# A graph layer on one core: the low parts of two more adjacency half tiles by a VectorE subtraction

**Profile.** The page is one execution under the profiler, slowest core; times in us unless marked ns, Lnnn a source line. Parts: engine busy times, 40 slices in busy tenths (PEclk is TensorE's granted clock), DMA queues, the critical chain, the costliest instruction groups (busy, mean ns, idle before and its releaser), DMA issues.

```text
span 123.5 us, 3459 instructions
## 1 busy us (share of the span) xinstructions
PE 109.6 (89%) x1415; PEld 89.7 (73%) x1415; DVE 99.5 (81%) x190; ACT 62.7 (51%) x224; POOL 7.3 (6%) x30
## 2 busy tenths in 40 slices
PE   3949998999999999999999999999999999998200
PEld 3747775888888898788878887888788888586100
DVE  0969997989999999999999999999970587112690
ACT  4778989989924793571280640913707451200000
POOL 7300750000000000000000000000000000000000
PEclk9985999999999999999999999999999999999955
DMA  3999252699930018000000000000000000000197
GB/s 94 351 361 372 75 132 48 135 332 396 392 115 0 0 18 327 5 0 5 0 0 0 5 3 5 0 0 5 3 5 0 3 0 5 5 0 5 44 363 273
DMA packets 6379, 11.99 MB, mean 97 GB/s; under 512 B 453, under 2 KB 1093, under 8 KB 6362
## 3 DMA queue, kind: packets, MB, share of 16 engines
q1 hardware_dynamic: 6170, 11.17, 26.1%
q0 software_dynamic: 192, 0.59, 1.9%
HBM read 9.66 MB, written 2.10 MB: 95 GB/s over the span
## 4 chain that ended last, share of the span: by engine, by line
PE 78%; DMA 9%; DVE 6%; issue 2%; SPq 1%; ACT 1%; POOL 1%; DVEq 0%; POOLq 0%
PE ps_a L960 16%; PE ps_g L910 14%; PE ps_g L977 13%; PE ps_g L979 12%; PE ps_g L978 12%; DMA w_W<-in_L_gnn_W_dram 4%; DMA words<-in_dst_dram,start 4%; DVE xn L683 3%; PE ps_m L1100 2%; PE ps_m L904 1%; POOL words L290 1%; PE ps_g L1100 1%; PE ps_m L1000 1%; PE ps_a L969 1%; PE ps_a L886 1%
## 5 line engine op out<-in xcount | busy, mean ns | idle before, releaser
L439 DVE TENSOR_TENSOR oh_lo<-iota,pairs 128x3072 f16<-128x3072 f16 x16 | 28.0, 1748 | 0.0
L977 PE MATMUL ps_g<-sup_hi,at_hi 128*128 128x512 f32 x64 | 26.1, 407 | 0.0
L979 PE MATMUL ps_g<-sup_hi,at_lo 128*128 128x512 f32 x64 | 25.0, 391 | 0.0
L978 PE MATMUL ps_g<-sup_lo,at_hi 128*128 128x512 f32 x64 | 24.9, 389 | 0.0
L960 PEld LDWEIGHTS ps_a<-words,oh_lo 128*128 128x128 f16 x768 | 20.6, 96 | 4.0 <-issue 4.0
L960 PE MATMUL ps_a<-words,oh_lo 128*128 128x48 f16 (+1 forms) x768 | 22.1, 183 | 0.2 <-issue 0.2
L754 ACT ACTIVATE h<-ps_g,w_unscale 128x512 f32<-128x512 f32 x8 | 5.5, 688 | 29.9 <-PE ps_g L979 29.9
L735 ACT ACTIVATE at_hi<-ps_a 128x128 fp32r<-128x128 f32 x64 | 16.6, 289 | 1.2 <-PE ps_a L960 1.2
L484 DVE TENSOR_TENSOR words<-oh_se,w_de 128x1536 f16<-128x1536 f16 x16 | 15.2, 948 | 0.0
L735 ACT ACTIVATION_READ_ACCUMULATOR at_hi<-ps_a 128x1 f32 x64 | 14.2, 222 | 0.0
L979 PEld LDWEIGHTS ps_g<-sup_hi,at_lo 128*128 128x128 f32 x64 | 12.0, 188 | 2.7
(11 more groups left out here) (148 smaller groups left out, 145.2 us busy)
## 6 DMA issues: line engine op xcount, KB each, us to landing
w_gW<-in_L_gnn_gW_dram SPq DMA_DIRECT2D x3, 1024.0 KB, 5.3
out_dram<-xn SPq DMA_DIRECT2D x7, 256.0 KB, 2.4
xn<-in_x_dram SPq DMA_DIRECT2D x3, 512.0 KB, 7.2
w_W<-in_L_gnn_W_dram SPq DMA_DIRECT2D x2, 512.0 KB, 4.7
w_W<-in_L_gnn_W_dram SPq DMA_DIRECT2D x1, 1024.0 KB
w_W<-in_L_gnn_gWs_dram SPq DMA_DIRECT2D x1, 1024.0 KB, 12.6
xn<-in_x_dram SPq DMA_DIRECT2D x2, 256.0 KB, 4.2
b_sb<-in_L_gnn_b_dram SPq DMA_DIRECT2D x1, 256.0 KB, 7.8
```

Of the source, the lines that this page charges most:

```text
L439: v.tensor_tensor(oh_lo[:, b].rearrange("p c (k two) -> p c k two", two=2), in_pairs(iota_16[:, :]).broadcast_to([P, HC, P // 2, 2]), cols ...
L977: mm(o, at_hi[:, par, s, :], sup_hi[:, s, :], start=False, stop=False, skip_group_check=True)
L978: mm(o, at_hi[:, par, s, :], sup_lo[:, s, :], start=False, stop=False, skip_group_check=True)
L979: last = mm(o, at_lo[:, par, s, :], sup_hi[:, s, :], start=False, stop=s == MT - 1, skip_group_check=True)
```

**Timings so far.**

- median of 3 runs: 124.39 us (124.38 to 125.62)
- the profiled execution: 125.26 us, its span 123.5 us
- PE busy: 109.6 us, 89%
- DVE busy: 99.5 us, 81%
- ACT busy: 62.7 us, 51%

**Reference program.**

```
h = maximum(layernorm(x), 0)                  # x: 1024 x 512
def gcn(h, W, b, act):
    support = h @ W
    msg = adj_vals[:, None] * support[src]    # 33792 edges, sorted by dst
    return act(segment_sum(msg, dst, 1024) + b)
h = gcn(h, W0, b0, relu)
h = gcn(h, W1, b1, identity)
g = sigmoid(segment_sum(h, graph_ids) / counts)[graph_ids]   # one graph: graph_ids are all 0
z = relu(relu(relu(g @ gW1 + gb1) @ gW2 + gb2) @ gW3 + gb3)
return x + z + (g @ gWs + gbs)
```

**Change tried.**

`SUB` goes from 2 to 1. The low parts of half tiles 2 and 3 (group 1) are made by two VectorE subtractions (L498), placed on VectorE behind the operands of half tile 5 and ahead of those of half tile 6. The two products with the negated identity (L969), which stood on TensorE between aggregate 0 and the build of half tile 4, and the two ScalarE copies (L741) are gone. Half tiles 0 and 1 keep the old way. The waits follow: aggregate 1 and the builds of half tiles 6 and 7 now wait for VectorE's subtractions, no longer for ScalarE's copies.

```
@@ -66,7 +66,7 @@
     EPS = 1e-5
     TOP = 2.0 ** 14
     TINY = 2.0 ** -60
-    SUB = 2
+    SUB = 1
     HALF = D // 2
```

**Estimate beforehand.** It took TensorE to set the end, with VectorE also full and feeding operands just in time. Sum: -0.61 + 0.61 (unused) + 1.1 = +1.1 us; 124.39 + 1.1 = 125.5 us, range 125.0 to 125.9 us.

**Effect.** Change in run time: +1.1%.

| | before | after | ratio |
|---|---|---|---|
| first comparison, 4 runs each | 124.91 us | 126.29 us (125.51 to 126.76) | 1.0112, 95% interval 1.0062 to 1.0163 |
| profiled execution | 125.26 us, span 123.5 us | 125.51 us, span 123.7 us | |

The account below looks back on a forecast made before the run.

Parts of the forecast that it names:

- Freed TensorE time is worth nothing: Ahead of TensorE's build of half tile 5: removing two products frees 0.61 us, unusable because VectorE's operands hold that build.
- The subtractions do not hold aggregate 1: VectorE's two subtractions end near 53.7 us, while TensorE builds half tile 5 until about 53.9 us, so nothing waits.
- build 6 is about level: TensorE's build of half tile 6: its VectorE operands come 1.27 us later, about level with its start.
- Build 8 slips: TensorE's build of half tile 8 starts about 1.1 us later: 1.27 - 0.22 + up to 0.1, and all work behind it.
- Build 12, with 0.36 us of slack, loses nothing more: TensorE's build of half tile 12: with TensorE already 1.1 us later, its 0.36 us of slack means no further loss.
- the way to the other side: VectorE runs further ahead in timed runs, absorbs the 1.27 us, and TensorE keeps its 0.61 us: 123.8 us.
- the base of 124.39 us: Time of the whole kernel before, to which the prediction added +1.1 us to reach 125.5 us.
- Within 1% at 0.65, slower by over 1% at 0.32: Chances given for the whole kernel's time; faster by over 1% got 0.03.

Follow-up runs that it names:

- the longer one: The changed kernel timed again without any edit, against the kernel before: 126.3 us over 12 runs, ratio 1.0088.
- the four experiments: Changed kernel again: 1.0088; kernel before without the two products: 0.9997; kernel before plus two subtractions: 1.0069; changed kernel with next group's subtractions cut: 0.9999.

**Why the prediction was right in its mechanism and wrong in its number.**

The main cause of the loss: the two subtractions stand in VectorE's queue, which was busy in 46.9 of the 47.0 us from 43 us to 90 us. They move all later operands back by 1.20 us, and TensorE's build of half tile 8 (build 8) had only 0.22 us to spare, of which 0.1 us is the hand-over (the time that lies between the end of its operands and the start of a build that waited for them). It starts 1.1 us late, and so does everything behind it on TensorE. With the two subtractions alone added to the kernel before, the stretch from the start of build 2 to the start of build 14 grew from 46.75 us to 47.82 us; with the whole change it grew to 47.86 us and, in a second trace, to 47.81 us. With the changed kernel's next two subtractions (half tiles 4 and 5) cut to 8 columns each, which takes 1.05 us off VectorE ahead of build 8, it was 46.76 us, and the time was 124.93 us (ratio 0.9999 to the kernel before, 0.9959 to 1.0038).

Point by point:

- Freed TensorE time is worth nothing: right. The build of half tile 5 was held by its operands already. Without the two products, and nothing added to VectorE, the kernel took 125.0 us against 125.24 us before (ratio 0.9997, 0.9962 to 1.0032), and the idle time ahead of that build rose from 0.24 us to 0.69 us; the stretch from build 2 to build 14 kept its length (46.74 us). The term was read slightly too large, 0.61 us: that is the span of two overlapping products. From their start to the start of the next build it was 50.91 - 50.45 = 0.46 us. It cancels in the sum.
- The subtractions do not hold aggregate 1, and build 6 is about level: right, but both are closer than the prediction saw. It set the end of the pair, near 53.7 us, against the end of build 5 at 53.9 us, but in the same trace aggregate 1's first product starts at 53.76 us already. In the trace after, the pair ends at 52.78 us and that product starts at 52.93 us, 0.15 us later, against 0.10 to 0.11 us at a build that is held. Build 6 had 1.28 us to spare and has 0.11 us after; it follows build 5 by 4.07 us, against 4.06 us before. A slightly longer insertion would have been paid for there already.
- Build 8 slips by 1.27 - 0.22 + up to 0.1 us (at most 1.15 us, put at 1.1 us): right, with one term too large. The pair lasts 1.27 to 1.28 us but occupies the queue for 52.70 - 51.50 = 1.20 us, since the next operation starts before the last one has ended. 1.20 - 0.22 + 0.11 = 1.09 us; measured 1.07 us at build 8 and 1.11 us up to build 14.
- Build 12, with 0.36 us of slack, loses nothing more, and the end moves with build 8: right. Builds 9 to 14 keep a distance of 4.07 to 4.08 us, build 12 starts 0.26 us behind the end of its operands, and from build 14 to the end of the span it is 34.3 us in both kernels.
- VectorE further ahead in the timed runs than in the trace, so that 123.8 us comes out (the way to the other side): it did not happen. The spare time at build 8 was 0.22 us again in the trace of the kernel without the two products (64.27 to 64.49 us), and none of the 16 runs of the changed kernel took less than 125.51 us.
- The predicted time, 124.39 + 1.1 = 125.5 us in a range of 125.0 to 125.9 us: wrong. This is the step that failed, and its wrong term is the base of 124.39 us, the median of three runs, which was 0.85 us too low. Those three spread over 1.24 us, and the profiled execution that every row came from took 125.26 us. Over 35 runs the kernel before took 125.24 us; with the +1.1 us that is 126.3 us, above the range, and the changed kernel measured 126.29 us (4 runs) and 126.3 us (12 runs). The range was narrower than the spread of the runs that its middle rested on.
- Within 1% at 0.65, slower by over 1% at 0.32: the difference lies on that line. The first comparison gave a ratio of 1.0112 (1.0062 to 1.0163), the longer one 1.0088 (1.0057 to 1.0119). The second, +1.10 us, has the narrower interval and agrees with the traces.

The Trainium skill, "DVE: scalar operands, raw-bit mode, write accounting and state across instructions", section "Flops that outlive an instruction", calls the DVE's queue "one in-order queue"; by that rule an insertion into a full queue shifts all that follows, and the traces agree, with the operands of half tile 8 complete 1.19 us later measured from the end of those of half tile 5 (64.87 - 51.59 = 13.28 us after, 64.52 - 52.43 = 12.09 us before). The Trainium skill, "Vector Engine (DVE) Microarchitecture Reference", section "Measured stream behaviour on trn2", gives 1.0417 ns per column plus about 75 ns per instruction after queue overlap, measured there on integer streams. For 512 columns that is an estimate of 608 ns from this page of the Trainium skill; the traces have 1.20 us for two, or 600 ns each, where the rows' duration is 678 to 688 ns.

**What to carry to other kernels.**

Before work moves from one engine to another, look for the tightest hand-over behind the place where it lands, at any distance: for each later consumer take the end of its operands and its own start, and compare the smallest gap with what is added. Here both engines were full, the freed 0.46 us was lost at the nearest hand-over, a hand-over 4 us behind had 1.28 us to spare and just escaped, and the added 1.20 us was paid at one that lay 13 us later, less its slack. Take an operation's cost in a full queue as the distance between starts, not as its duration, and give a forecast of an absolute time at least the spread of the runs that its base comes from.

**What the runs showed beside that.**

The difference between launches that the traces show arises ahead of this stretch. In six traces (the kernel before, the changed kernel, and the four experiments) build 2 starts between 41.43 and 42.53 us, a spread of 1.1 us (41.57 and 42.41 us in the two traces of the same changed kernel), while the stretch behind it is 46.74 to 46.76 us in the three without the loss and 47.81 to 47.86 us in the three with it, and the rest to the end of the span is 34.25 to 34.32 us in all. From 24 us to 41 us TensorE is busy without a break in all six, at a granted clock of 1.00, so the difference lies ahead of 24 us. A lower clock is not what makes a launch late there: in the first 12 us the granted clock is 0.86 and 0.88 in the two traces with the earliest build 2 (41.43 and 41.57 us), and 1.00 in the one with the latest (42.53 us). What makes the difference was not settled. For differences of 1%, distances inside the traces told more than a handful of timed runs: four runs each left an interval of 1.0062 to 1.0163, and one trace of each kernel gave +1.11 us.
